# A Mamba block and a mixture of experts on one core: the opening rescheduled

**Profiler page.** The page is one execution under the profiler, slowest core; times in us unless marked ns, Lnnn a source line. Parts: engine busy times, 40 slices in busy tenths (PEclk is TensorE's granted clock), DMA queues, the critical chain, the costliest instruction groups (busy, mean ns, idle before and its releaser), DMA issues. The chain is left out here.

```text
span 656.7 us, 10769 instructions
## 1 busy us (share of the span) xinstructions
PE 579.8 (88%) x3570; PEld 464.2 (71%) x3570; DVE 601.8 (92%) x1121; ACT 521.8 (79%) x803; POOL 582.3 (89%) x408
## 2 busy tenths in 40 slices
PE   7558768879998999999998999999998997899896
PEld 5335655557876886777777776787676786788896
DVE  3889999999999999999999999999999999997543
ACT  2758677899998899898998989898898978775632
POOL 1398999999999999999999999999999999996344
PEclk9769788999999899999999999999999998999998
DMA  8660372174003730166004720156003820100000
GB/s 251 267 277 20 129 299 101 68 280 186 17 5 129 268 150 17 68 225 257 17 12 153 272 114 16 69 225 257 1 4 129 315 103 0 29 5 2 17 1 16
DMA packets 28438, 78.41 MB, mean 119 GB/s; under 512 B 4160, under 2 KB 19680, under 8 KB 20192
## 3 DMA queue, kind: packets, MB, share of 16 engines
q1 hardware_dynamic: 28384, 77.74, 31.7%
HBM read 75.11 MB, written 2.62 MB: 118 GB/s over the span
## 5 line engine op out<-in xcount | busy, mean ns | idle before, releaser
L403 POOL TENSOR_TENSOR hb<-u,b_all 128x1024 f32<-128x1024 f32 x128 | 305.0, 2389 | 9.3 <-DVE u L850 5.6
L867 DVE TENSOR_TENSOR_SCAN s_ps<-s_ps,hb 128x512 f32<-128x512 f32 x184 | 222.1, 1218 | 3.3 <-POOL hb L403 2.3
L585 ACT ACTIVATE s_ps<-dt,a_neg 128x512 f32<-128x512 f32 x256 | 169.8, 685 | 37.7 <-DVE hb L874 27.9
L1193 PE MATMUL y_ps<-ident,hb 128*128 128x128 f32 x1024 | 145.0, 278 | 11.9 <-DVE hb L874 6.1
L1193 PEld LDWEIGHTS y_ps<-ident,hb 128*128 128x128 f32 x1024 | 122.4, 144 | 35.3 <-issue 11.2
L511 ACT ACT_TABLE_LOAD x111 | 142.4, 1283 | 2.7 <-PEq L1472 0.7
L417 POOL TENSOR_TENSOR act<-act,w_feat 128x512 f32<-128x512 f32 (+1 forms) x99 | 114.1, 1157 | 27.4 <-DVE act L946 15.3
L874 DVE TENSOR_TENSOR hb<-s_ps,c_all 128x512 f32<-128x512 f32 x184 | 123.4, 677 | 1.3
L638 ACT ACTIVATE silu_g<-g_ps 128x512 f32<-128x512 f32 (+3 forms) x126 | 69.4, 551 | 48.8 <-PE g_ps L1238 42.0
L946 DVE TENSOR_TENSOR act<-silu_g,u_ps 128x512 f32<-128x512 f32 (+3 forms) x126 | 77.6, 616 | 22.1 <-ACT silu_g L638 11.1
L410 POOL TENSOR_TENSOR hb<-hb,c_all 128x512 f32<-128x512 f32 x72 | 91.8, 1278 | 2.6 <-DVE hb L867 2.6
(11 more groups left out here) (173 smaller groups left out, 901.5 us busy)
## 6 DMA issues: line engine op xcount, KB each, us to landing
b_all<-bc_dram SPq DMA_DIRECT2D x32, 1024.0 KB, 6.8
c_all<-bc_dram SPq DMA_DIRECT2D x32, 1024.0 KB, 4.8
xln<-in_L_attn_x_dram SPq DMA_DIRECT2D x8, 256.0 KB, 2.9
x<-in_L_attn_x_dram SPq DMA_DIRECT2D x8, 256.0 KB, 6.2
out_dram<-y_out SPq DMA_DIRECT2D x7, 256.0 KB, 2.6
c_all<-in_L_ffn_wg_dram SPq DMA_DIRECT2D x1, 704.0 KB, 4.8
c_all<-in_L_ffn_wu_dram SPq DMA_DIRECT2D x1, 704.0 KB, 6.2
w_down<-in_L_ffn_wd_dram SPq DMA_DIRECT2D x1, 704.0 KB, 5.0
```

Of the source, the lines that this page charges most:

```text
L403: G.tensor_tensor(hb[:, n % SLOTS:n % SLOTS + 2], u[:, h].unsqueeze(1).broadcast_to([P, 2, L]), b_all[:, s:s + 2], ALU.mult).then_inc(bu_r ...
L585: A.activation(s_ps[:, n % BANKS], dt[:, h], ACT.Exp, scale=a_neg[:, h, s:s + 1]).then_inc(dA_ready, 1)
L867: V.tensor_tensor_scan(h_of, s_ps[:, n % BANKS], hb[:, n % SLOTS], 0.0, ALU.mult, ALU.add).then_inc(scan_done, 1)
L1193: last = T.matmul(y_ps[:, q], hb[:, n % SLOTS, P * q:P * q + P], ident[:], start=False, stop=(k % NS == NS - 1), is_transpose=True, skip_g ...
```

**Old kernel.**

| what | value |
|---|---|
| time before, median of 3 runs | 658.46 us (657.08 to 659.53) |
| the profiled execution's own time | 658.61 us |
| its span in the profile | 656.7 us |
| busy in the span: DVE, POOL, PE, ACT | 601.8, 582.3, 579.8, 521.8 us |
| busy from 0 to 36 us: DVE, POOL, PE, ACT | 20.34, 10.92, 23.00, 19.94 us |
| busy from 36 to 100 us: DVE, POOL, PE, ACT | 63.63, 61.16, 47.77, 44.38 us |
| busy from 200 to 300 us: DVE, POOL | 97.85, 97.15 us |
| busy from 400 to 500 us: DVE, POOL | 98.95, 98.74 us |
| busy from 600 to 657 us: PE, DVE, POOL, ACT | 49.06, 27.60, 27.39, 23.59 us |

**Computes.**

```python
x = x + _layernorm(_L0_attn_ref(_layernorm(x)))      # x: (8, 512, 128)
x = x + _layernorm(_L0_ffn_ref(_layernorm(x)))
# attn: a selective scan (256 channels, 16 states)
xi, z = jnp.split(x @ W_in, 2, axis=-1)
xc = silu(causal_conv4(xi) + conv_b)
dt_r, Bp, Cp = jnp.split(xc @ W_x, [64, 80], axis=-1)
dt = softplus(dt_r @ W_dt + b_dt)
h = exp(dt * A) * h + dt * B * x                      # per token
y = einsum('bds,bs->bd', h, C) + xc * D
out = (y * silu(z)) @ W_out
# ffn: 8 experts of width 176, top 2, and a shared part of width 352
hg, hu = einsum('th,ehi->eti', xf, wg), einsum('th,ehi->eti', xf, wu)
y = einsum('te,eth->th', wdense, einsum('eti,eih->eth', silu(hg) * hu, wd))
y = y + silu(xf @ swg) * (xf @ swu) @ swd
```

**Modification.** The rounded parts of the weights are written by ACT and not by DVE, in two steps, ahead of and between the two silus of input 0's convolution. All four rests are computed by DVE together, after the statistics of input 1; before, that of the routed up weights came after u of input 0. The exp/log table is loaded before `take_xproj(0)` and stays, and the two silus of z of input 0 come later, among the exponentials. The shared weights' loads go beside the routed ones on semaphores of their own; `s_down` and `w_down` are loaded behind `load_x(1)`. The rest of each list is reordered as well, the loop body in a few places and the closing in many.

```diff
-        taps_loaded, early_loaded, raw_loaded, late_loaded = (
+        taps_loaded, early_loaded, gate_loaded, up_loaded, late_loaded = (
...
-        EARLY, RAW, LATE = 9, 4, 1 + NSH
+        EARLY, RAW, LATE = 9, 2, 1 + NSH
...
+            for w, full, shared, swiglu, loaded in ((wg, w_gate, swg, s_gate, gate_loaded), (wu, w_up, swu, s_up, up_loaded)):
+                sp.dma_start(full.rearrange("p (e r) -> p e r", e=NE), w.rearrange("e m r -> m e r")).then_inc(loaded, 16)
+                sp.dma_start(swiglu, shared).then_inc(loaded, 16)
+
+            def late_weights():
+                for j, n in enumerate(SHARED):
+                    sp.dma_start(s_down[0:n, j, :], swd[P * j:P * j + n, :]).then_inc(late_loaded, 16)
+                sp.dma_start(w_down[:], wd.rearrange("e r h -> (e r) h").rearrange("(p j) h -> p j h", p=P))\
+                  .then_inc(late_loaded, 16)
...
             def opening():   # SP
-                load_x(1); store_bc(0); load_b(0, 0); load_c(0, 0); load_b(0, 1); load_c(0, 1); load_xres(0)
-                load_c(0, 2); load_b(0, 2); load_c(0, 3); load_b(0, 3); store_bc(1); load_x(2); load_b(1, 0)
+                load_xres(0); load_x(1); late_weights(); store_bc(0); load_b(0, 0); load_c(0, 0); load_xres(1)
+                load_b(0, 1); load_c(0, 1); load_b(0, 2); load_c(0, 2); load_b(0, 3); load_x(2); load_c(0, 3)
...
+            def round_gate():   # ACT
+                acte.wait_ge(gate_loaded, 16 * RAW)
+                A.copy(s_gate_hi[:], s_gate).then_inc(hi_ready, 1)
+                A.copy(w_gate_hi[:], w_gate.rearrange("p (m j) -> p j m", j=ROUTED)).then_inc(hi_ready, 1)
+
+            def round_up():
+                acte.wait_ge(up_loaded, 16 * RAW)
+                A.copy(s_up_hi[:], s_up).then_inc(hi_ready, 1)
+                A.copy(w_up_hi[:], w_up.rearrange("p (m j) -> p j m", j=ROUTED)).then_inc(hi_ready, 1)
+
+            def load_exponentials():
+                table(EXP_LOG)
...
-                if b == 0:
-                    table(EXP_LOG)
...
-                normalize_x(0); take_xnT(0); silu_conv(0, 0); silu_conv(0, 1); silu_z(0, 0); take_xproj(0)
-                silu_z(0, 1); take_dt(0, 0); softplus_log(0, 0); normalize_x(1); discount(0, 0); take_dt(0, 1)
-                discount(0, 1); discount(0, 2); softplus_log(0, 1); take_xnT(1); discount(0, 3)
+                normalize_x(0); take_xnT(0); round_gate(); silu_conv(0, 0); round_up(); silu_conv(0, 1)
+                load_exponentials(); take_xproj(0); take_dt(0, 0); softplus_log(0, 0); silu_z(0, 0)
+                discount(0, 0); take_dt(0, 1); discount(0, 1); discount(0, 2); softplus_log(0, 1)
+                discount(0, 3); normalize_x(1); discount(0, 4); discount(0, 5); silu_z(0, 1); discount(0, 6)
...
-            def round_weights():   # DVE
-                dve.wait_ge(raw_loaded, 16 * RAW)
-                for full, hi in ((s_gate, s_gate_hi), (s_up, s_up_hi), (packed(w_gate), w_gate_hi), (packed(w_up), w_up_hi)):
-                    V.tensor_copy(hi[:], full).then_inc(hi_ready, 1)
...
-            def rest_of_first_weights():
+            def rest_of_gate():
+                dve.wait_ge(hi_ready, 2)
+                rest_of(s_gate, s_gate_hi, s_gate_lo)
+                rest_of(packed(w_gate), w_gate_hi, w_gate_lo)
+
+            def rest_of_up():
                 dve.wait_ge(hi_ready, 4)
-                rest_of(s_gate, s_gate_hi, s_gate_lo)
                 rest_of(s_up, s_up_hi, s_up_lo)
-                rest_of(packed(w_gate), w_gate_hi, w_gate_lo)
-
-            def rest_of_last_weights():
                 rest_of(packed(w_up), w_up_hi, w_up_lo)
...
-                stats_x(0); weave_taps(); round_weights(); stats_x(1); rest_of_first_weights(); make_dt(0, 0)
-                add_relu(0, 0); make_u(0, 0); rest_of_last_weights(); scan(0, 0); scan(0, 1); times_c(0, 0)
+                stats_x(0); weave_taps(); stats_x(1); rest_of_up(); rest_of_gate(); make_dt(0, 0)
+                add_relu(0, 0); make_u(0, 0); scan(0, 0); scan(0, 1); times_c(0, 0); scan(0, 2); scan(0, 3)
...
-                transpose_xn(0); project_xi(0, 0); project_xi(0, 1); project_z(0, 0); project_x(0)   # PE
-                project_z(0, 1); project_dt(0, 0); start_y(0, 0); project_dt(0, 1); transpose_xn(1)
+                transpose_xn(0); project_xi(0, 0); project_xi(0, 1); project_x(0); project_dt(0, 0)
+                start_y(0, 0); project_z(0, 0); project_z(0, 1); project_dt(0, 1); sum_unit(0, 0)
```

More of the change, by code:

```diff
@@ new lines, in opening @@
+                discount(0, 19); discount(0, 20); take_dt(1, 0); discount(0, 21); softplus_log(1, 0)
+                discount(0, 22); discount(0, 23); discount(0, 24); discount(0, 25); discount(0, 26)
+                take_yT(0, 0); discount(0, 27); discount(0, 28); discount(0, 29); silu_z(1, 0)
+                discount(0, 30); discount(0, 31); take_dt(1, 1); discount(1, 0); softplus_log(1, 1)
+                discount(1, 1); discount(1, 2); discount(1, 3); silu_z(1, 1); take_yT(0, 1); discount(1, 4)
@@ new lines, in opening @@
+                normalize_x(2); discount(1, 5); take_xnT(2); normalize_o(0); discount(1, 6); discount(1, 7)
+                discount(1, 8); discount(1, 9); silu_conv(2, 0); discount(1, 10); discount(1, 11)
+                discount(1, 12); normalize_x1(0); discount(1, 13); take_x1T(0); discount(1, 14)
+                discount(1, 15); silu_conv(2, 1); discount(1, 16); take_xproj(2); discount(1, 17)
+                discount(1, 18); discount(1, 19); discount(1, 20); router_exp(0); silu_tile(0, 0)
@@ new lines, in opening @@
+                silu_tile(0, 1); take_w_feat(0); silu_tile(0, 2); discount(1, 21); take_dt(2, 0)
+                discount(1, 22); softplus_log(2, 0); discount(1, 23); discount(1, 24); discount(1, 25)
+                silu_tile(0, 3); silu_z(2, 0); discount(1, 26); discount(1, 27); discount(1, 28)
+                silu_tile(0, 4); take_yT(1, 0); silu_tile(0, 5); discount(1, 29); discount(1, 30)
+                discount(1, 31); take_dt(2, 1); discount(2, 0); softplus_log(2, 1); silu_tile(0, 6)
@@ new lines, in opening @@
+                discount(2, 15); silu_tile(0, 13); silu_conv(3, 1); discount(2, 16); take_x1T(1)
+                take_xproj(3); discount(2, 17); discount(2, 18); discount(2, 19); router_exp(1)
+                discount(2, 20); silu_tile(1, 0); silu_tile(1, 1); take_w_feat(1); silu_tile(1, 2)
+                discount(2, 21); take_dt(3, 0); discount(2, 22); normalize_f(0); discount(2, 23)
+                discount(2, 24); softplus_log(3, 0); discount(2, 25); silu_tile(1, 3); discount(2, 26)
+                discount(2, 27); discount(2, 28); silu_tile(1, 4); silu_z(3, 0); silu_tile(1, 5)
@@ L683, in iteration @@
+                discount(2, 29); discount(2, 30); take_yT(2, 0); discount(2, 31); take_dt(3, 1)
+                discount(3, 0); softplus_log(3, 1); discount(3, 1); discount(3, 2); discount(3, 3)
+                silu_tile(1, 6); silu_z(3, 1); silu_tile(1, 7); take_yT(2, 1); silu_tile(1, 8); discount(3, 4)
+                discount(3, 5)
             def iteration(i):
@@ new lines, in closing @@
+                silu_tile(5, 11); silu_tile(5, 12); discount(7, 13); normalize_x1(6); discount(7, 14)
+                discount(7, 15); silu_tile(5, 13); discount(7, 16); take_x1T(6); discount(7, 17)
+                discount(7, 18); discount(7, 19); silu_tile(6, 0); discount(7, 20); discount(7, 21)
+                router_exp(6); silu_tile(6, 1); normalize_f(5); silu_tile(6, 2); silu_tile(6, 3)
+                discount(7, 22); discount(7, 23); take_w_feat(6); discount(7, 24); discount(7, 25)
@@ new lines, in closing @@
+                silu_tile(6, 4); silu_tile(6, 5); silu_tile(6, 6); discount(7, 26); discount(7, 27)
+                discount(7, 28); silu_tile(6, 7); take_yT(7, 0); silu_tile(6, 8); discount(7, 29)
+                discount(7, 30); discount(7, 31); silu_tile(6, 9); silu_tile(6, 10); silu_tile(6, 11)
+                take_yT(7, 1); silu_tile(6, 12); normalize_o(7); take_yT(8, 1); silu_tile(6, 13)
+                normalize_x1(7); take_x1T(7); silu_tile(7, 0); normalize_o(8); silu_tile(7, 1); normalize_f(6)
@@ new lines, in closing @@
+                silu_tile(7, 2); router_exp(7); silu_tile(7, 3); normalize_x1(8); silu_tile(7, 4)
+                take_w_feat(7); silu_tile(7, 5); take_x1T(8); silu_tile(7, 6); silu_tile(7, 7)
+                silu_tile(7, 8); silu_tile(7, 9); silu_tile(7, 10); silu_tile(7, 11); router_exp(8)
+                silu_tile(7, 12); silu_tile(7, 13); silu_tile(8, 0); silu_tile(8, 1); silu_tile(8, 2)
+                silu_tile(8, 3); silu_tile(8, 4); take_w_feat(8); silu_tile(8, 5); silu_tile(8, 6)
+                silu_tile(8, 7); silu_tile(8, 8); silu_tile(8, 9); silu_tile(8, 10); silu_tile(8, 11)
@@ L772, in _ @@
+                normalize_f(7); silu_tile(8, 12); silu_tile(8, 13); normalize_f(8)
             table(SILU)
@@ L997, in opening @@
```

(83 more changed lines are left out.)

332 lines of the change are left out of this document (105 added, 227 removed).

**Forecast.** DVE was taken to set the pace from the first scan on; -4.2 us at that scan, 0.3 us for late silus and -0.2 us for body and closing were put at 654.2 us, range 650.5 to 657.8.

**Outcome.** Run time went up by 0.58%.

| kernel | time, median | ratio to before, 95% interval |
|---|---|---|
| before | 659.4 us (11 runs, 657.08 to 660.26) | 1 |
| changed | 662.36 us (11 runs, 661.23 to 664.2) | 1.0058 (1.0042 to 1.0073) |

The account below looks back on a forecast made before the run.

Parts of the forecast that it names:

- DVE sets the pace from the first scan on: From the first scan: bringing DVE's and POOL's first unit forward reaches the end almost whole, if the feeders keep up.
- POOL's first product: Ahead of the first scan: without DVE's weights' rest beside it, this product, 4.65 us for the usual 2.37, gains 2.3 us.
- The chain from the second silu to softplus: Input 0's opening: fewer table loads and no silu of z shrink this span from 10.3 to about 7.4 us, -2.9 us.
- The price of the casts: Opening on ACT: the casts it takes over delay input 0's second silu, taken as 1.0 us.
- the second case: ACT needs as long as DVE's 2.67 us for the strided cast, pushing the second silu from 17.9 to about 19.5 us.
- Sum at the first scan: Start of the first scan: -2.9 - 2.3 + 1.0 = -4.2 us, so at about 31.7 us for 35.91.
- My own terms behind it: After the first scan: 0.3 us lost to the late silus of z, 0.2 us gained in body and closing.
- The silus of z cost ACT four more table loads later: ACT, after the opening chain: the loads fall mostly in its waits for DVE and cost 0.3 us.
- Body and closing: Loop body and closing lists: together put at -0.2 us.
- a worse closing on PE: Closing, PE busy 49.06 of 57 us: order is lost and 5 us more come up than the start gains, 661.0 us.
- the other way to 661.0 us: Late silus of z and input 1's later projection starve DVE; 5 us more come up than the start gains.

Follow-up runs that it names:

- the new closing alone: The kernel before with the new closing lists of all five engines, nothing else changed: 660.34 us against 658.5 us, ratio 1.0029.
- the opening alone: The changed kernel with the loop body and the closing of the kernel before: 662.28 us, ratio to before 1.0054.
- the new head and the old rest: New opening up to about unit 8 of input 0, casts on DVE, then the lists of the kernel before: 657.75 us, ratio to before 0.9989.

**Why the prediction was wrong.**

I forecast 654.2 us, 4.3 us faster; it came out at 662.36 us, 0.58% slower (0.42 to 0.73%). The main cause: ACT's casts hold up the second silu of input 0 by about 2 us, PE stands idle behind it and falls to half clock, which makes the next two projections 2.7 us longer, and this eats the whole gain before the first scan; with the casts put back on DVE alone, the kernel takes 657.23 us, 0.999 of before. That explains why no gain came. That it turned into a loss has a second part, for which my sum had no term: behind the first scan the rest of the new opening makes DVE wait 4.5 us, for 1.7 before, and 3.5 of the 4.5 us are at units 0, 10 and 21 of input 1.

- **What bounds the kernel.** I said that DVE sets the pace from the first scan on, so a gain there reaches the end. Right, as far as the lists behind it stay: with the last of the rests moved ahead of dt in the kernel before, the first scan started 1.73 us sooner and the kernel was 1.5 us faster (657.18 us, ratio 0.9977, 0.9965 to 0.9988). The Trainium skill states in "SBUF — State Buffer", section "SBUF: two separate sides", that a DVE operation with two SBUF inputs and a GpSimd operation that reads SBUF exclude each other on a shared port pair; the traces agree: POOL's first product took 4.65 us beside DVE's rest and 2.35 us once that was gone.
- **The chain from the second silu to softplus.** I forecast 7.4 us for 10.3, as table loads and a silu leave it. The changed kernel took 9.9 us. With PE kept busy during the cast, by twelve transposes that nobody reads, it took 7.2 us. So the removal was sized rightly, and what I left out was PE's clock: I had PE's projections at 2.0 and 1.1 us, and they took 3.73 and 2.04. The page of before had the sign of it, the clock at 7 and 6 tenths in its second and third slice (16 to 49 us), behind PE's pause from 23 us on; by making PE wait for a cast, with no projection of z left there, the change brought the half clock forward onto the chain. In "TensorE: Matmul & The Clock Gate", section "What's actually happening", the Trainium skill says that the array's clock is halved when it has been idle and released by activity; the rows agree, with PE idle for 2.71 us around the fall at 19.6 us, and the clock at 1.00 up to 25 us with the twelve transposes, which filled 1.47 us of that pause.
- **The price of the casts.** For the delay of the second silu I took 1.0 us, between ACT's rate for plain copies and DVE's 2.67 us for the strided read; for the second case I had put the end of this silu at 19.5 us, and it came at 20.21. The strided cast takes ACT 2.65 to 2.69 us, as long as DVE, so the second silu started at 19.54 us for 17.18, 2.4 us later; 0.4 us of it is that input 0's transpose was copied later, 9.71 us for 9.30, behind the loads. This term was mis-sized: 2.0 us by the casts alone, or 2.4 with the late copy, for 1.0.
- **Sum at the first scan.** Forecast 4.2 us ahead, at 31.7 us; it came at 35.57, 0.34 us ahead, and the measured terms make that up: 3.1 (10.3 less 7.2) + 2.3 (POOL's first product) - 2.4 (the second silu) - 2.7 (the clock) = 0.3 us. My own terms behind it, 0.3 us lost and 0.2 gained, add up to 4.1 us and 654.4 us, not 654.2; that slip changes nothing. With the casts on DVE it came at 31.00 us.
- **"The silus of z cost ACT four more table loads later, mostly in its waits for DVE; I take 0.3 us."** In the changed kernel this term was about right: DVE waits 0.44 us at its second scan, behind the first late silu, and not behind the second. That depends on the order of DVE's list: with the same late silus and DVE's old order behind the head, a lead of 4.27 us was down to 0.45 us at unit 16, after waits of 1.24 us behind the late silu of z and 2.37 us behind the late convolution of input 1.
- **The reordered rest of the opening.** My sum had no term for it, without a reason, and this step failed. DVE's waits behind the first scan, up to 235 us, rose from 1.7 to 4.5 us; 1.30, 1.31 and 0.89 us of them are at units 0, 10 and 21 of input 1. The first is there in all four traces with the whole new opening (0.77 to 1.30 us) and in none with the old lists, so it goes with the new order. The second is PE's clock again: DVE waits there for ACT, and ACT for PE's projection of input 2, which took 6.11 us. With the old lists DVE waits for it two units later, and when this projection took 3.67, 5.18, 5.29 and 6.74 us, it waited 0, 0.20, 0.32 and 1.76 us. The third is 0.84 to 0.89 us in three of the four, and 0.41 us in one of those with the old lists. How much of these two is the order and how much the clock of the profiled execution isn't settled. A lead of 0.3 us less the 2.8 us of added waits makes 2.5 us slower. In two variants with the old lists behind the first scan, the new closing alone and the rests moved, the waits were 0.4 and 0.8 us rather than 1.7 us, which would make 3.4 to 3.8 us; by the ratio it is 3.8 us.
- **Body and closing.** I put both together at -0.2 us, and named a worse closing on PE as the way to a slower kernel, at 661.0 us. The new closing lists alone cost 0.29% (0.08 to 0.5%), 1.9 us; beside the new opening no such cost can be told apart, 1.0054 for the opening alone and 1.0058 for all. As the other way to 661.0 us I named late silus and a later projection of input 1 that starve DVE; DVE was starved, but by the late silus only in its first 0.44 us. And that figure came near 662.36 us by luck: it lets the rest lose 5 us and the start gain its 4.2 us, which was not there.

**What to carry to other kernels.**

Before work is moved into an engine's pauses, look at who waits behind those pauses: here ACT's "pause" was the moment just before PE's input was ready, and a 2.65 us operation stood in the way. An idle PE ahead of a critical chain costs twice, once by the wait and again by its clock; here twelve transposes of no use held the clock up. In the kernel before, the z projection stood in that place and the clock didn't fall; whether putting it back would have been enough beside the casts was not tried. And an engine that "has time" later may still be the feeder of the limit with only three buffers between them: whether a detour of 3.2 us is longer than they last depends on the order of the limiting engine's own list, so the two lists are moved together and measured together.

**What the runs showed of the hardware.**

- A strided fp32 read (1408 elements per partition, eleven elements apart) takes 2.65 to 2.73 us as an ACT cast and 2.63 to 2.67 us as a DVE cast in these traces, about 1.9 ns an element, while 352 contiguous elements take 0.48 and 0.34 us. The Trainium skill tells in "SBUF — State Buffer", section "Door 1: The DMA port swizzle", of 16-byte lines that are only read at full rate when they are hit more than once; a stride of 44 bytes hits each once, and the rows agree with it on both engines.
- A change of ACT's table costs 1.28 us, with the next function right behind it: the detour around the late silu of z, 39.49 to 42.68 us in the kernel with the new head and the old rest, is 1.28 + 0.60 + 1.28 us and next to nothing else. In "ScalarE: Activation LUTs", section "What ACT_TABLE_LOAD costs", the Trainium skill adds a drain of about 1.38 us to each; in these timelines no such time is to be seen, and the measurement decides.
- The executions of one program spread with their mean granted clock. In the changed kernel with twelve added transposes, the four at a clock of 0.967 to 0.969 took 658.58 to 659.49 us, the four at 0.958 to 0.962 took 661.8 to 662.6 us. So how much of the time runs at half clock isn't the same in each execution, and a schedule tuned on one of them meets the others too.
